# Cosine attention: values projected in turn 0 of each tile, into the mix's bank for the first seven turns, with rings of 8 tiles of values and 6 of q and k

### What does this kernel compute?

```python
qkv = x @ in_proj_weight.T + in_proj_bias
q, k, v = jnp.split(qkv, 3, axis=-1)
q, k, v = (to_heads(q), to_heads(k), to_heads(v))
attn = jnp.einsum('nhld,nhmd->nhlm', _normalize(q), _normalize(k))
ls = jnp.exp(jnp.minimum(logit_scale, LOGIT_SCALE_MAX))
attn = jax.nn.softmax(attn * ls[None], axis=-1)
o = jnp.einsum('nhlm,nhmd->nhld', attn, v)
o = o * head_scale[None]
return o.transpose(2, 0, 1, 3).reshape(L, N, C) @ out_w.T + out_b
```

### Which lines change?

The lag of the values' projection goes from 6 to 0, so that a tile's values are projected in the turn of its q and k, ahead of them in TensorE's order. In turns 0 to 6, when there is no mix yet, the values go through the mix's bank `ps_o`, and neither projection waits for the other's copies; from turn 7 on through `ps_x` as before, with the same waits. The ring of values grows from 2 to 8 tiles and is zeroed slot by slot, with the copies waiting for their slot; the ring of q and k grows from 4 to 6.

```diff
@@ -932,10 +932,10 @@
 
     qkv_w = w["cos_qkv"]
     loaded = w["done"]["cos"], w["counts"]["cos"]
-    L_N, L_P, L_K, L_S, L_V, L_T, L_PV, L_O = 1, 2, 4, 5, 6, 6, 7, 8
+    L_N, L_P, L_K, L_S, L_T, L_PV, L_O = 1, 2, 4, 5, 6, 7, 8
     TURNS = NT + L_O + 1
-    VRING = 2
-    QRING = 4
+    VRING = L_PV + 1
+    QRING = 6
     STEPS = 11
     FIRST_SCALE, FIRST_C = 0.703952253, 2.38924456
     KEPT = FIRST_SCALE * FIRST_SCALE
@@ -978,7 +978,7 @@
         ps_k = mem.ps("ps_k")
         ps_o = mem.ps("ps_o")
 
-        vblk_zeroed, ones_set = mem.sem("vblk_zeroed"), mem.sem("ones_set")
+        slot_zeroed, ones_set = mem.sem("slot_zeroed"), mem.sem("ones_set")
         capped, gain_set, constants_set = mem.sem("capped"), mem.sem("gain_set"), mem.sem("constants_set")
         qk_mm, qk_copied, squared = mem.sem("qk_mm"), mem.sem("qk_copied"), mem.sem("squared")
         norm_summed, floored, guessed, step_done = mem.sem("norm_summed"), mem.sem("floored"), mem.sem("guessed"), mem.sem("step_done")
@@ -994,6 +994,10 @@
 
             return i - lag if 0 <= i - lag < NT else None
 
+        def values_bank(i):
+
+            return ps_o if i < L_PV else ps_x
+
         def done_by(i, lag):
 
             return min(max(i - lag + 1, 0), NT)
@@ -1008,13 +1012,16 @@
             def _(pe):
                 def project_qk(i, n):
                     wait(pe, qk_copied, n)
-                    wait(pe, v_even, done_by(i, L_V))
-                    wait(pe, v_odd, done_by(i, L_V))
+                    if i >= L_PV:
+                        pe.wait_ge(v_even, n + 1)
+                        pe.wait_ge(v_odd, n + 1)
                     layer(pe, ps_x[:, 0:2 * DIM], [big[0:HALF, 0, columns(n)], big[0:HALF + 1, 1, columns(n)]],
                           [qkv_w[0:HALF, 0, 0:2 * DIM], qkv_w[0:HALF + 1, 1, 0:2 * DIM]]).then_inc(qk_mm, 1)
 
                 def project_values(i, n):
-                    wait(pe, qk_copied, done_by(i - 1, 0))
+                    bank = values_bank(i)
+                    if i >= L_PV:
+                        pe.wait_ge(qk_copied, n)
                     wait(pe, v_even, n)
                     wait(pe, v_odd, n)
                     for a in range(2):
@@ -1022,7 +1029,7 @@
                             rows = HALF + c
                             for odd in range(2):
                                 c0 = 2 * DIM + odd * HALF
-                                last = pe.matmul(ps_x[span(odd, SEQ), span(a, HALF)], big[0:rows, c, n * P + a * SEQ:n * P + (a + 1) * SEQ],
+                                last = pe.matmul(bank[span(odd, SEQ), span(a, HALF)], big[0:rows, c, n * P + a * SEQ:n * P + (a + 1) * SEQ],
                                                  qkv_w[0:rows, c, c0:c0 + HALF], start=(c == 0), stop=(c == 1))
                     last.then_inc(v_mm, 1)
 
@@ -1057,8 +1064,9 @@
 
                 def mix(n):
                     pe.wait_ge(pt_ready, n + 1)
-                    pe.wait_ge(v_even, n + 1)
-                    pe.wait_ge(v_odd, n + 1)
+                    pe.wait_ge(v_even, min(n + L_PV, NT))
+                    pe.wait_ge(v_odd, min(n + L_PV, NT))
+                    pe.wait_ge(ones_set, 2)
                     wait(pe, o_done, n)
                     for c in range(2):
                         for b in range(PAIRS):
@@ -1079,8 +1087,8 @@
 
                 pe.wait_ge(*loaded)
                 for i in range(TURNS):
-                    if tile(i, L_V) is not None:
-                        project_values(i, tile(i, L_V))
+                    if tile(i, 0) is not None:
+                        project_values(i, tile(i, 0))
                     if tile(i, L_PV) is not None:
                         mix(tile(i, L_PV))
                     if tile(i, L_O) is not None:
@@ -1098,19 +1106,19 @@
             def _(act):
                 act.wait_ge(capped, 1)
                 act.activation(scale_exp[:, :], scale_min[:, :], ACT.Exp).then_inc(gain_set, 1)
-                act.wait_ge(ones_set, 2)
                 for i in range(TURNS):
                     n = tile(i - 1, L_K)
                     if n is not None:
                         act.wait_ge(qkt_mm, n + 1)
                         wait(act, scored, n - 1)
                         act.activation(qkT[:, n % 2, :, :].rearrange("p m t -> p (m t)"), ps_k[0:HALF, :], ACT.Copy).then_inc(qkt_ready, 1)
-                    n = tile(i, L_V)
+                    n = tile(i, 0)
                     if n is not None:
+                        act.wait_ge(slot_zeroed, min(n + 1, VRING))
                         act.wait_ge(v_mm, n + 1)
                         wait(act, mixed, n - VRING + 1)
                         act.activation(vblk[span(0, SEQ), n % VRING, :, :, span(0, HD)],
-                                       ps_x[span(0, SEQ), 0:DIM].rearrange("p (a b d) -> p a b d", a=2, d=HD),
+                                       values_bank(i)[span(0, SEQ), 0:DIM].rearrange("p (a b d) -> p a b d", a=2, d=HD),
                                        ACT.Copy).then_inc(v_even, 1)
                     n = tile(i, L_T)
                     if n is not None:
@@ -1139,8 +1147,9 @@
 
             @block.gpsimd
             def _(pool):
-                pool.memset(vblk[:, :, :, :, :], 0.0).then_inc(vblk_zeroed, 1)
-                pool.wait_ge(vblk_zeroed, 1)
+                for slot in range(VRING):
+                    pool.memset(vblk[:, slot, :, :, :], 0.0).then_inc(slot_zeroed, 1)
+                pool.wait_ge(slot_zeroed, VRING)
                 for hh in range(2):
                     wait(pool, ones_set, hh)
                     pool.memset(vblk[span(hh, SEQ), :, :, :, SUMS + hh:SUMS + hh + 1], 1.0).then_inc(ones_set, 1)
@@ -1212,12 +1221,13 @@
                 dve.tensor_scalar(gain[:, :, 0:HEADS], scale_exp[:, :].unsqueeze(1).to_broadcast([P, 2, HEADS]), ROOT_SCALE, None,
                                   ALU.mult).then_inc(gain_set, 1)
                 for i in range(TURNS):
-                    n = tile(i, L_V)
+                    n = tile(i, 0)
                     if n is not None:
+                        dve.wait_ge(slot_zeroed, min(n + 1, VRING))
                         dve.wait_ge(v_mm, n + 1)
                         wait(dve, mixed, n - VRING + 1)
                         dve.tensor_copy(vblk[span(1, SEQ), n % VRING, :, :, span(1, HD)],
-                                        ps_x[span(1, SEQ), 0:DIM].rearrange("p (a b d) -> p a b d", a=2, d=HD)).then_inc(v_odd, 1)
+                                        values_bank(i)[span(1, SEQ), 0:DIM].rearrange("p (a b d) -> p a b d", a=2, d=HD)).then_inc(v_odd, 1)
                     n = tile(i, L_PV)
                     if n is not None:
                         pairs = ps_o[:, 0:HH * (SUMS + 2)].rearrange("p (b f) -> p b f", b=HH)
```

### What did one profiled run look like?

How to read it: one execution, slowest core, us unless ns; L and a number is a source line. 1 busy time by engine, 2 the same in 40 slices (tenths; PEclk the granted TensorE clock), 3 DMA queues, 4 the chain that set the end, 5 groups by cost and what they waited for, 6 DMA issues and landing times. The chain is left out here.

```text
span 1160.6 us, 27912 instructions
## 1 busy us (share of the span) xinstructions
PE 1069.3 (92%) x10396; PEld 903.4 (78%) x10396; DVE 744.4 (64%) x1585; ACT 591.5 (51%) x1065; POOL 497.1 (43%) x703
## 2 busy tenths in 40 slices
PE   6999998699998899987999987995999988999997
PEld 6988887578887788873777776763788868899987
DVE  4667665268887497762777775861788864545532
ACT  0333333168786366543777764852778852332231
POOL 3456646247776221214666661220677750211110
PEclk8999999689999899996999998997999999999999
DMA  9742332113331111100000002862133212322221
GB/s 256 198 145 95 105 125 82 42 43 96 93 102 49 36 55 54 54 28 1 3 2 3 3 3 83 255 206 62 56 93 104 86 52 61 85 69 55 73 67 42
DMA packets 99898, 90.54 MB, mean 78 GB/s; under 512 B 19142, under 2 KB 93449, under 8 KB 98762
## 3 DMA queue, kind: packets, MB, share of 16 engines
q1 hardware_dynamic: 93386, 82.73, 24.5%
q10 hardware_dynamic: 6400, 6.29, 1.5%
HBM read 54.26 MB, written 34.73 MB: 77 GB/s over the span
## 5 line engine op out<-in xcount | busy, mean ns | idle before, releaser
L224 PE MATMUL patch_ps_patch<-front_patch_w,patch_raw 128*128 128x192 f32 x384 | 66.9, 332 | 7.8 <-DMA patch_raw<-in_patches 7.8
L509 POOL TENSOR_TENSOR patch_hT_low<-patch_hT,patch_hT_high 128x512 fp32r<-128x512 f32 x48 | 65.5, 1384 | 14.3 <-DVE patch_hT_high L557 14.1
L224 PEld LDWEIGHTS patch_ps_patch<-front_patch_w,patch_raw 128*128 128x128 f32 x384 | 64.3, 194 | 8.8 <-DMA patch_raw<-in_patches 6.8
L224 PE MATMUL last_ps_f<-weights_fc,last_hT 128*128 128x192 f32 x384 | 67.0, 328 | 0.8 <-ACT last_hT L1919 0.8
L224 PEld LDWEIGHTS last_ps_f<-weights_fc,last_hT 128*128 128x128 f32 x384 | 62.2, 190 | 2.6 <-ACT last_hT L1919 1.7
L1919 ACT ACTIVATE last_hT<-last_ps_h,weights_ffn_shift 128x512 f32<-128x512 f32 x48 | 33.1, 689 | 57.8 <-PE last_ps_h L264 57.8
L1947 POOL TENSOR_TENSOR last_rstd<-last_vare,last_power 128x4 f32<-128x4 f32 x8 | 8.1, 1014 | 121.9 <-DVE last_vare L1980 121.9
L224 PE MATMUL cos_ps_x<-weights_cos_qkv,by_token 97*128 97x384 f32 (+1 forms) x128 | 54.5, 552 | 5.3 <-ACT cos_qk L1129 2.4
L868 POOL TENSOR_TENSOR tok_probs<-tok_probs,tok_rtotal 128x768 f32<-128x768 f32 x32 | 47.1, 1471 | 26.8 <-DVE tok_rtotal L926 26.2
L868 POOL TENSOR_TENSOR ffn_probs<-ffn_probs,ffn_rtotal 128x768 f32<-128x768 f32 x32 | 47.1, 1472 | 26.7 <-DVE ffn_rtotal L926 26.5
L479 ACT ACTIVATE patch_hT<-patch_ps_h,weights_ff_b 128x512 f32<-128x512 f32 x48 | 33.1, 689 | 48.7 <-PE patch_ps_h L264 42.8
(11 more groups left out here) (304 smaller groups left out, 3310.1 us busy)
## 6 DMA issues: line engine op xcount, KB each, us to landing
patch_raw<-in_patches SPq DMA_DIRECT2D x8, 1536.0 KB, 7.9
scratch_y<-patch_yT ACTq DMA_DIRECT2D x16, 384.0 KB, 8.3
weights_part_xs<-scratch_y SPq DMA_DIRECT2D x16, 384.0 KB, 3.5
scratch_zn<-router_znT SPq DMA_DIRECT2D x16, 384.0 KB, 3.5
weights_part_xs<-scratch_zn SPq DMA_DIRECT2D x16, 384.0 KB, 3.5
ffn_res<-scratch_zb SPq DMA_DIRECT2D x16, 200.0 KB, 2.8
scratch_x<-patch_x SPq DMA_DIRECT2D x8, 384.0 KB, 3.0
tok_res<-scratch_x SPq DMA_DIRECT2D x16, 192.0 KB, 2.7
```

The lines of the kernel that those rows point to most:

```text
L224: last = pe.matmul(out, a, b, start=(n == 0), stop=(n == len(lhs) - 1))
L509: pool.tensor_tensor(hT_low[:, k, :], hT[:, k % HRING, :], hT_high[:, k, :].bitcast(F32), ALU.subtract).then_inc(h_low, 1)
```

### How long did it take before?

| what | us |
|---|---|
| time, median of 3 runs | 1167.08 (1165.81 to 1167.19) |
| the profiled execution: its own time | 1162.34 |
| the profiled execution: its span in the trace | 1160.6 |
| mean granted clock of TensorE | 0.954 |
| first matmul of the cosine phase | 524.3 |
| last copy of the cosine phase ends | 706.0 |
| TensorE busy in 575 to 625 us, the phase's middle | 50.00 of 50.00, at clock 1.00 |
| TensorE busy in 685 to 690 us, in its drain | 3.14 of 5.00, at clock 1.00 |

### Faster or slower?

The kernel now needs 0.67% more time.

The changed kernel takes 1175.59 us (median of 12 runs, 1170.21 to 1179.80), the kernel before 1166.74 us (12 runs, 1161.38 to 1169.75). The ratio is 1.0067 with a 95% interval of 1.0049 to 1.0085: slower by 0.7%, where faster by 0.3% was forecast.

What follows compares the result with a forecast made beforehand. The prediction took TensorE to have no idle time in the steady turns, so only fill and drain could move. 3.3 us from the fill plus 0.2 in the drain gave 1167.08 - 3.5 = 1163.6 us, range 1160.6 to 1168.2.

Steps and rivals of the forecast that it cites:

- The steady turns do not change: Steady turns of the cosine attention: TensorE has no idle time and its work per turn stays, so nothing moves there.
- The drain gives only 0 to 0.3 us: Last turns: six values projections leave, but GpSimd waits 2.15 us for the qkT copy anyway; gain 0 to 0.3 us.
- A values projection costs about 1.4 us at the half clock: Fill, turns 0 to 5: at clock 0.50 it fills TensorE's 0.58 us idle gap while q and k are copied.
- The clock rises some 4 us after the start of the fill: Fill: gapless TensorE raises the clock; a q and k projection then takes 1.46 us, a turn about 2.1.
- The first scaled q and k (qkn) still come at about 537 us: Fill: qkn waits for norms of tiles 0 and 1; turn 0 longer, turn 1 shorter, so its time stays.
- The transposes of tile 0 then start at the end of qkn: Fill: they start at about 537.8 us, where before they started at 541.11, 3.1 us after qkn's end.
- steady state comes 3.3 us sooner: End of fill: earlier transposes and the larger q and k ring bring scores and steady state forward by 3.3 us.
- The strongest way to the other side: Fill: clock stays at 0.50, five turns grow from 3.51 to some 4.3 us, kernel 1171 us; slower had chance 0.14.

### Why was the prediction wrong?

The main cause of the loss is TensorE's clock in the phase's fill, the stretch from the phase's first matmul to the second copy of the transposed probabilities. In the changed kernel the clock stays at 0.50 (1.2 GHz) from the start at 524.8 us until 563.5; before it rose at 542.6. The fill takes 42.2 us instead of 33.2. With nothing but the values' 16 matmuls added to each of the first six turns, rings, copies and drain as before, the kernel took 1173.45 us against 1166.49, a ratio of 1.0055 (1.0026 to 1.0084). With the same products added as 4 matmuls, each with 128 tokens as its weights instead of 64, it took 1162.46 us, and the clock rose at 530.6. With 28 wide matmuls (128x128) ahead of the changed kernel's phase, which bring the clock to 1.00, it took 1167.38 us instead of 1175.59, their own 5.0 us included.

Point by point:

- The steady turns do not change: right. The middle takes 120.0 us against 119.7.
- The drain gives only 0 to 0.3 us, as its cycle runs through mask, scores, transposes and copies: right as to the chain, where GpSimd waits 2.15 us for the qkT copy again. That it gives 0 to 0.3 us can't be read from the times. The drain came out 2.0 us longer in the trace, with a fall of the clock near 700 us, but the same fall stood there when the values' matmuls were put back into the drain alone (1174.22 us, not told apart from 1175.59). Over the traces the drain ranges from 29.7 to 33.6 us by where the clock falls.
- A values projection costs about 1.4 us at the half clock and runs while q and k are copied: right. It is 1.48 us, the gap is gone, and a turn takes 4.34 us.
- The clock rises some 4 us after the start of the fill: this step failed. It was drawn from one row: before the rise at 542.6 us TensorE had run without a gap since 538.39, so a gapless run seemed enough. The changed kernel ran without a gap for 38 us, and the clock did not rise. What TensorE ran in the gaps decided it: with 16 matmuls of 64 tokens by 96 columns there the clock stayed at 0.50, and with 4 matmuls of the same products over 128 tokens, or 6 of 128x128, of about the same length, it rose 4.9 and 4.3 us after the first of them. The Trainium skill, "TensorE: Matmul & The Clock Gate", section "What's actually happening", says that the gate is set by how busy the engine has been recently and that activity releases the throttle. By that rule the changed fill should have been fast early. The wide matmuls' trace agrees (clock at 1.00 from 530.6 us), the changed kernel's does not (4.00 us busy of 4.00 at 0.50): here a full busy share in the profile was not enough.
- The first scaled q and k (qkn) still come at about 537 us, as turn 0 is longer and turn 1 shorter: this step failed too. It came at 540.78 us, 16.0 us after the phase's first matmul instead of 12.8. It waits for the norms of tiles 0 and 1, and with the clock at 0.50 two values projections of 1.48 us stand ahead of tile 1's q and k while only one gap of 0.65 us closes: TensorE is done with them after 8.7 us instead of 6.5. With the clock up, the 28 matmuls ahead in both kernels, the changed kernel still had its first transposes 1.2 us later than the kernel before (12.2 us after the first projection against 11.0).
- The transposes of tile 0 then start at the end of qkn, where they stood 3.1 us behind it, and steady state comes 3.3 us sooner: the first half is right only with the clock up. In the changed kernel they stood 4.7 us behind qkn; with the 28 matmuls ahead they waited for qkn itself, 0.59 us. The second half no run shows. With the 28 matmuls ahead of both kernels, the first scores came 1.4 us later in the changed one while both ran at 1.00 (15.1 us after the first projection against 13.7). Its fill was 1.1 us shorter in the end (26.6 against 27.7), but the other's clock was at 0.50 for 6.8 us of that. The gain that a fuller TensorE can give here is the early clock's: with 6 identity matmuls added to each of the first six turns of the kernel before, and nothing moved, the fill took 28.5 us against 33.2.
- The strongest way to the other side, a clock that stays at 0.50, gives 1171 us: this is what happened, but the size was too small. It counted 0.8 us in each of five turns, 4 us. Up to the first transposes 4.8 us were lost (21.6 us from the phase's first matmul against 16.8): 3.2 by the later qkn and 1.6 by the longer wait behind it. Another 4.2 us went behind them, where projections, scores and transposes of the next turns still ran at 0.50, while the kernel before had most of them at 1.00.

What stays open: which property of the small matmuls counts. They differ from the wide ones in tokens per matmul, in columns streamed per matmul and in their number, all at once, and these were not tried one by one. Each kernel has one trace. In all three with small matmuls added at 0.50 the clock stayed there past 563 us, but of the ten executions of the kernel before with them one took 1166.63 us and the others 1172.47 or more, and what its clock did in the fill is not known. The changed kernel with its own values as wide matmuls was not run. The part of the loss beyond the fill, 1.9 us by the medians, is inside the intervals; rings and copies alone were not tried.

### What carries over to other kernels?

Moving work into idle gaps of an engine whose clock is at its lower level is not free, even where the gaps are real: ask what kind of matmul goes in, and look at the granted clock of the stretch, not at the busy share. In a fill that starts at the lower level, try wide matmuls in the gaps; the same products in 4 matmuls instead of 16 were worth 9 to 11 us of 1173 here. Once the clock was up, the small matmuls in the fill's gaps did not bring it down. And ask what the moved work delays: ahead of the second tile's q and k, it put off the first scores by 1.4 us even with the clock up.

### What did the runs show of the hardware?

- TensorE busy in 4.00 of 4.00 us, stretch after stretch from 528 to 562 us, with a granted clock of 0.50, in the changed kernel. The mix was 2.86 us of projections of 96 by 128 weights and 384 columns and 1.48 us of small matmuls per turn, later with transposes and scores.
- The same mix after a rise holds the clock. In the changed kernel with 28 wide matmuls ahead the clock rose at 528.4 us, and the turns of small values and wide projections kept it at 1.00 through the whole fill, over a wait of 1.66 us. The kernel before with the same 28 matmuls, with gaps of 0.58 us in place of the values, fell back to 0.50 at 548.3 us, in a gap of 0.99 us behind small matmuls; without the 28 it fell at 549.4 us, in a gap of 0.84 us.
- The same 28 matmuls of 128x128 brought the clock up 3.6 us after the first of them in one trace (524.8 to 528.4) and 4.9 us after it in the other (526.3 to 531.2). The same page of the Trainium skill, in the same section, says that the point of this rise varies from run to run; these two traces agree that it does.
- Where the clock falls in the drain differs between traces of like instructions: with the drain of the kernel before it fell at 706.4 us in one, at 700.8 in another, and at 691.6, for 10.2 us, in a third. Differences of 2 to 4 us between the drains of single traces were read as such.
